# One ring of four PSUM banks instead of two rings of two, in a recurrent layer with a gated feed-forward

## What was changed

All four banks form one ring. One list, `bank_order`, holds every user in the order in which TensorE runs them, and the user at place r takes bank r mod 4 and waits for the eviction of the user at place r - 4, whatever its kind. The order of the work on each engine stays, and so do all waits for data.

```diff
-def gemm_order():
+def bank_order():
 
     for key in first_gated():
+        what, nb, mh, p = key
+        if mh == 0 and what == "gate":
+            for q in range(4 * p, 4 * p + 4):
+                yield ("xn", q)
+        if 2 <= mh < 14 and what == "up" and p == 0:
+            yield ("xn", 2 * mh + 4)
+            yield ("xn", 2 * mh + 5)
         yield key
...
     for tt in range(8):
+        yield ("conv", 0, tt)
         yield ("f2", 0, tt, 0)
+        yield ("ut", 0, tt)
...
     for i in range(NI):
         at = fillers(i)
+        more = i + 1 < NI
         for st in range(8):
             for k in range(2):
-                if (st, k) in at:
-                    yield at[st, k]
+                if more and k < len(units(st)):
+                    yield ("conv", i + 1, units(st)[k])
+                if more and st == 7:
+                    yield ("s", i + 1, k)
+                if more and k == 1 and st < 7:
+                    yield ("ut", i + 1, units(st)[0])
+                if more and k == 1 and st in (5, 6):
+                    yield ("wt", i + 1, st - 5)
+                yield at[st, k]
+            if more and len(units(st)) == 2:
+                yield ("ut", i + 1, units(st)[1])
+            yield ("y", i, st)
...
-        ps_g = [es.enter_context(nc.psum_tensor("ps_g%d" % k, [128, 512], F32)) for k in range(2)]
         ps_t = es.enter_context(nc.psum_tensor("ps_t", [128, 2048], F32))
-        ps_y = [es.enter_context(nc.psum_tensor("ps_y%d" % k, [128, 512], F32)) for k in range(2)]
+        ps_b = [es.enter_context(nc.psum_tensor("ps_b%d" % k, [128, 512], F32)) for k in range(4)]
...
         def bank(key):
-            return ps_y[use[key] % 2][:, :]
+            return ps_b[pos[key] % 4][:, :]
...
             def bank_free(key):
-                r = no[key]
-                if r >= 2:
-                    prev = order[r - 2]
-                    e.wait_ge(act_evac if taker[prev[0]] == "act" else dve_evac, taken[prev])
-                return ps_g[r % 2]
+                r = pos[key]
+                if r >= 4:
+                    prev = users[r - 4]
+                    if prev[0] == "s":
+                        e.wait_ge(scan_done, 2 * prev[1] + prev[2] + 1)
+                    elif prev[0] not in taker:
+                        e.wait_ge(ring_act, rtaken[prev])
+                    elif taker[prev[0]] == "act":
+                        e.wait_ge(act_evac, taken[prev])
+                    else:
+                        e.wait_ge(dve_evac, taken[prev])
+                return bank(key)
...
-            def ring_free(key):
-                k = use[key]
-                if k >= 2:
-                    prev = ring[k - 2]
-                    if prev[0] == "s":
-                        e.wait_ge(scan_done, 2 * prev[1] + prev[2] + 1)
-                    else:
-                        e.wait_ge(ring_act, rtaken[prev])
-                return bank(key)
...
             def conv(i, k):
-                ps = ring_free(("conv", i, k))
+                ps = bank_free(("conv", i, k))
```

More of the change, by code:

```diff
@@ L106, in gemm_order @@
     for tt in range(8):
+        yield ("conv", 0, tt)
         yield ("f2", 0, tt, 0)
-    for p in range(4):
-        yield ("x1", 2, p)
+        yield ("ut", 0, tt)
+    yield ("x1", 2, 0)
+    yield ("x1", 2, 1)
+    yield ("wt", 0, 0)
+    yield ("wt", 0, 1)
+    yield ("x1", 2, 2)
+    yield ("x1", 2, 3)
+    yield ("s", 0, 0)
+    yield ("s", 0, 1)
     for i in range(NI):
         at = fillers(i)
+        more = i + 1 < NI
         for st in range(8):
             for k in range(2):
-                if (st, k) in at:
-                    yield at[st, k]
+                if more and k < len(units(st)):
[10 more added lines that the diff above has]
+            yield ("y", i, st)
     for nb in range(1, NB):
         for mh in gated_rest(nb):
[L118 to L121, removed]
+            for what in ("gate", "up"):
+                for p in range(2):
+                    yield (what, nb, mh, p)
         for half in (1, 0):
@@ L127, in gemm_order @@
             yield ("e", q, half)
[L130 to L153, removed]
 def slab_order():
@@ L335, in build_nc @@
         block = es.enter_context(nc.Block())
-        order = list(gemm_order())
+        taker = {"x1": "act", "x2": "act", "gate": "act", "f2": "act", "up": "dve", "e": "dve"}
+        users = list(bank_order())
+        pos = {key: r for r, key in enumerate(users)}
+        order = [key for key in users if key[0] in taker]
         no = {key: r for r, key in enumerate(order)}
-        ring = list(ring_order())
+        ring = [key for key in users if key[0] not in taker]
         use = {key: k for k, key in enumerate(ring)}
@@ L342, in build_nc @@
         slab_no = {key: w for w, key in enumerate(slabs)}
-        taker = {"x1": "act", "x2": "act", "gate": "act", "f2": "act", "up": "dve", "e": "dve"}
         taken = {}
@@ L383, in hid_of @@
             return hid[:, 1024 * k:1024 * (k + 1)]
-        def e_bank(n):
-            return (ps_y[0], ps_y[1], ps_g[0], ps_g[1])[n % 4]
         def slab(w):
@@ L622, in in_proj @@
                 for k in range(NK):
-                    ins = e.matmul(ps[:, :], w[:, 128 * k:128 * (k + 1)],
+                    ins = e.matmul(ps, w[:, 128 * k:128 * (k + 1)],
                                    xnt[:, TOK * k + 512 * p:TOK * k + 512 * (p + 1)],
@@ L633, in gated @@
                     lo = TOK * k + 1024 * nb + 512 * p
-                    ins = e.matmul(ps[:, :], w[:, 128 * k:128 * (k + 1)], xnt[:, lo:lo + 512],
+                    ins = e.matmul(ps, w[:, 128 * k:128 * (k + 1)], xnt[:, lo:lo + 512],
                                    start=(k == 0), stop=(k == NK - 1))
@@ L667, in u_transpose @@
             def u_transpose(i, k):
-                ps = ring_free(("ut", i, k)).bitcast(BF16)
+                ps = bank_free(("ut", i, k)).bitcast(BF16)
                 e.wait_ge(ring_act, rtaken["conv", i, k])
@@ L675, in w_transpose @@
             def w_transpose(i, k):
-                ps = ring_free(("wt", i, k)).bitcast(BF16)
+                ps = bank_free(("wt", i, k)).bitcast(BF16)
                 e.wait_ge(w_done, i + 1)
@@ L683, in states @@
             def states(i, h):
-                ps = ring_free(("s", i, h))
+                ps = bank_free(("s", i, h))
                 if h == 0:
@@ L696, in outputs @@
             def outputs(i, st):
-                ps = ring_free(("y", i, st))
+                ps = bank_free(("y", i, st))
                 if st == 0:
@@ L720, in xn_transpose @@
             def xn_transpose(q):
-                ps = ring_free(("xn", q)).bitcast(BF16)
+                ps = bank_free(("xn", q)).bitcast(BF16)
                 e.wait_ge(xn_done, q + 1)
@@ L730, in down @@
                 for k in range(NH):
-                    ins = e.matmul(ps[:, :], hid_of(nb, k)[:, 128 * tt:128 * (tt + 1)],
+                    ins = e.matmul(ps, hid_of(nb, k)[:, 128 * tt:128 * (tt + 1)],
                                    wd[:, 512 * (NH * half + k):512 * (NH * half + k + 1)],
@@ L808, in tensor_program @@
                 for half in range(2):
[L809 to L816, removed]
+                    ps = bank_free(("e", q, half))
                     for k in range(NI):
-                        ins = e.matmul(e_bank(n)[:, :], xgc(s, k)[:, 128 * r:128 * (r + 1)],
+                        ins = e.matmul(ps, xgc(s, k)[:, 128 * r:128 * (r + 1)],
                                        wout(k)[:, 512 * half:512 * (half + 1)],
@@ L825, in take @@
                 e.wait_ge(gemm_done, no[key] + 1)
-                return ps_g[no[key] % 2][:, :]
+                return bank(key)
             def in_proj(key):
@@ L1086, in hid_evac @@
                 e.scalar_tensor_tensor(hid_of(nb, mh)[:, 512 * p:512 * (p + 1)],
-                                       ps_g[no[key] % 2][:, :], cns[:, 2:3], gat[:, lo:lo + 512],
+                                       bank(key), cns[:, 2:3], gat[:, lo:lo + 512],
                                        ALU.mult, ALU.mult).then_inc(dve_evac, 1)
@@ L1240, in vector_program @@
                         e.wait_ge(ex_done, n - 1)
-                    e.tensor_tensor(t, e_bank(n)[:, :], bob[:, cols], ALU.add).then_inc(dve_evac, 1)
+                    e.tensor_tensor(t, bank(("e", q, half)), bob[:, cols], ALU.add).then_inc(dve_evac, 1)
                     e.wait_ge(dve_evac, taken["e", q, half])
```

## The computation

```python
def layer(x):                                   # x: 16 x 2048 x 1024
    xn = layernorm(x)
    # recurrent branch, 2048 inner channels, 16 states each
    x1, x2 = split(xn @ in_proj_w.T + in_proj_b)
    u = silu(causal_conv4(x1) + conv_b)         # per channel, 4 taps
    dt = exp(log_dt); dA = exp(dt * exp(A_log)); dB = dt * B_param
    h_t = dA * h_(t-1) + dB * u_t               # over time, per channel and state
    y_t = sum_n(h_t * C_param)
    s = (y * silu(x2)) @ out_proj_w.T + out_proj_b
    # gated feed-forward, hidden 3072, int weights times 1/127
    f = (silu(xn @ wg.T) * (xn @ wu.T)) @ wd.T
    return x + s * silu(f)
```

## The kernel as it stood

| | before |
|---|---|
| time, median of 3 (range) | 1987.73 us (1987.23 to 1989.06) |
| the profiled execution's own time | 1994.92 us |
| its span, slowest core (all cores) | 1993.4 us (1980.2 to 1993.4) |
| granted TensorE clock of the cores | 0.995 to 0.998 |
| TensorE busy | 1922.4 us (96%) |
| VectorE busy | 910.1 us (46%) |
| ScalarE busy | 653.3 us (33%) |
| one dense eviction of `up` on VectorE | 751 ns |
| one dense eviction of `gate` on ScalarE | 687 ns |

### Profiler output for the unedited kernel

How to read it: one execution, slowest core, us unless ns; L and a number is a source line. 1 busy time by engine, 2 the same in 40 slices (tenths; PEclk the granted TensorE clock), 3 DMA queues, 4 the chain that set the end, 5 groups by cost and what they waited for, 6 DMA issues and landing times.

```text
span 1993.4 us, 40607 instructions; the slowest of 8 cores (1980.2 to 1993.4 us)
## 1 busy us (share of the span) xinstructions
PE 1922.4 (96%) x15360; PEld 898.1 (45%) x15360; DVE 910.1 (46%) x819; ACT 653.3 (33%) x1003; POOL 163.0 (8%) x292
## 2 busy tenths in 40 slices
PE   4999999999999999999999999999999999999998
PEld 2444444444444444444444444444444444444443
DVE  6852003687877778778773210122101221036565
ACT  3652223556665555555442111122111221100000
POOL 0113100000000000000002310122100110000000
PEclk9999999999999999999999999999999999999999
DMA  8979635576667666666727960477602555058993
GB/s 220 219 154 157 110 85 115 128 165 162 165 165 172 160 155 152 163 144 157 180 49 122 154 96 24 93 115 112 115 31 50 77 77 106 30 160 241 271 266 110
DMA packets 142393, 270.60 MB, mean 136 GB/s; under 512 B 20352, under 2 KB 75904, under 8 KB 140160
## 3 DMA queue, kind: packets, MB, share of 16 engines
q1 hardware_dynamic: 78656, 164.17, 31.9%
q0 software_dynamic: 47616, 75.52, 26.2%
q10 hardware_dynamic: 15936, 28.32, 4.1%
HBM read 281.46 MB, written 61.96 MB: 172 GB/s over the span
## 4 chain that ended last, share of the span: by engine, by line
PE 83%; SPq 7%; DMA 6%; issue 2%; DVE 1%; ACT 1%; DVEq 0%; ACTq 0%; POOLq 0%
PE ps_g L634 31%; PE ps_g L623 17%; PE ps_g L731 16%; PE ps_g L818 6%; PE ps_y L818 6%; DMA x1r<-x_dr 4%; SPq L446 3%; SPq L456 3%; DMA xin<-x 2%; PE ps_t L650 2%; PE ps_y L716 1%; PE ps_y L709 1%; PE ps_y L663 1%; PE ps_y L672 1%; SPq L485 1%
## 5 line engine op out<-in xcount | busy, mean ns | idle before, releaser
L634 PE MATMUL ps_g<-xnt,wsl 128*128 128x512 bf16 x3072 | 673.6, 381 | 10.3 <-ACT xnt L892 4.6
L623 PE MATMUL ps_g<-xnt,wsl 128*128 128x512 bf16 x2048 | 483.4, 380 | 4.4 <-issue 3.9
L634 PEld LDWEIGHTS ps_g<-xnt,wsl 128*128 128x128 bf16 x3072 | 299.2, 98 | 373.5 <-issue 22.6
L1086 DVE SCALAR_TENSOR_TENSOR hid<-ps_g,pack_sb,gat 128x512 bf16<-128x512 f32 x182 | 136.6, 751 | 613.3 <-PE ps_g L634 608.2
L1049 DVE TENSOR_TENSOR tsb<-ps_t,pbf_sb 128x2048 bf16<-128x2048 f32 x128 | 292.7, 2287 | 153.4 <-PE ps_t L650 153.2
L731 PE MATMUL ps_g<-wd,hid 128*128 128x512 bf16 x1456 | 318.7, 379 | 2.4 <-DVE hid L1086 2.4
L623 PEld LDWEIGHTS ps_g<-xnt,wsl 128*128 128x128 bf16 x2048 | 185.5, 98 | 218.9 <-issue 32.6
L853 ACT ACTIVATE gat<-ps_g,pack_sb 128x512 bf16<-128x512 f32 x192 | 131.5, 687 | 464.5 <-PE ps_g L634 464.4
L731 PEld LDWEIGHTS ps_g<-wd,hid 128*128 128x128 bf16 x1456 | 141.7, 98 | 174.5 <-issue 5.1
L908 ACT ACTIVATE gst<-ps_g,pack_sb 128x512 bf16<-128x512 f32 x64 | 44.0, 688 | 295.7 <-PE ps_g L731 295.7
L842 ACT ACTIVATE sx<-ps_g,pack_sb 128x512 bf16<-128x512 f32 x128 | 88.0, 687 | 154.4 <-PE ps_g L623 154.4
(11 more groups left out here) (68 smaller groups left out, 1186.9 us busy)
## 6 DMA issues: line engine op xcount, KB each, us to landing
x1r<-x_dr SPq DMA_DIRECT2D x512, 128.6 KB, 5.9
wsl<-wgr POOLq DMA_DIRECT2D x96, 256.0 KB, 4.4
wsl<-wur POOLq DMA_DIRECT2D x96, 256.0 KB, 4.4
x_dr<-x1h SPq DMA_DIRECT2D x128, 128.8 KB
xin<-x SPq DMA_DIRECT2D x32, 512.0 KB, 10.8
xg_dr<-yt SPq DMA_DIRECT2D x16, 1024.0 KB
wd<-wdt POOLq DMA_DIRECT2D x48, 256.0 KB, 6.7
xnt<-xg_dr SPq DMA_DIRECT2D x12, 1024.0 KB, 10.8
```

Source lines behind the costliest of these rows:

```text
L623: ins = e.matmul(ps[:, :], w[:, 128 * k:128 * (k + 1)], xnt[:, TOK * k + 512 * p:TOK * k + 512 * (p + 1)], start=(k == 0), stop=(k == NK - 1))
L634: ins = e.matmul(ps[:, :], w[:, 128 * k:128 * (k + 1)], xnt[:, lo:lo + 512], start=(k == 0), stop=(k == NK - 1))
L1086: e.scalar_tensor_tensor(hid_of(nb, mh)[:, 512 * p:512 * (p + 1)], ps_g[no[key] % 2][:, :], cns[:, 2:3], gat[:, lo:lo + 512], ALU.mult, AL ...
```

## A guess before measuring

TensorE was taken to bound the kernel, with only bank waits to win: 8.8 + 1.3 + 2.0, or 12 us, less 1 to 2 us for rows from DRAM. Forecast 1977 us, 8 times in 10 between 1971 and 1984.

## Measured

Run time went down by 0.57%.

| | before | after |
|---|---|---|
| time, median of all 5 runs | 1987.97 us | 1979.59 us |
| time, median of the undisturbed runs (5 before, 3 after) | 1987.97 us | 1976.21 us |
| ratio after to before, 95% interval | | 0.9943 (0.9922 to 0.9964) |
| the profiled execution's own time | 1994.92 us | 1976.21 us |
| its span, slowest core (all cores) | 1993.4 us (1980.2 to 1993.4) | 1974.7 us (1959.7 to 1974.7) |

The kernel is faster by 0.57%, 11 us by the ratio. In some runs, whatever the kernel, the cores of one die show a lower granted clock (two of the five after, at 2155.5 and 2251.65 us), so the ratios, and all times from here on, are of the other, undisturbed runs alone; of the changed kernel these took 1975.98 to 1979.59 us. Measured again beside later experiments, the same change gave 0.9924 (0.9894 to 0.9954).

A forecast was written before the change was run, and what follows sets the result against it.

The forecast's parts named there:

- That TensorE bounds the kernel and only waits can be won: Whole kernel: TensorE busy for 96% of the span, so only its waits for banks can be returned.
- The wait for the copy of u: Convolution after the step with two transposes of u: its 15 waits for ScalarE's copy, 8.8 us, all go.
- The wait for the scan: Wait of 1.8 us for the scan: falls on a dense group one Toeplitz product later, leaving perhaps 0.5 us; 1.3 us go.
- 2 us from the dense groups' waits for VectorE's hid (the eviction of `up`) and ScalarE's gate: Dense groups: of waits of 2.3 us for hid and 2.1 us for gate, about 2 us go, the rest in the start.
- 1 to 2 us taken back by rows from DRAM: Convolutions already wait 8.2 us for input rows; an earlier TensorE may wait longer there, taking back 1 to 2 us.
- That no wait across the two old rings would bind: New waits (dense group for y, y for a convolution): evictions lie at least a dense group ahead, none expected to bind.
- The other side: Rows take back all the saving, early xn transposes wait behind VectorE's evictions of up (24, 5 us): 1992 us; slower at 0.04.

## Afterwards

### Why the prediction was right, and where its terms were off

The kernel became faster because two kinds of bank waits of the convolutions went away. In one step of each channel block (step 4) the convolution waited for ScalarE's copy of the second u out of its bank; that step fell from 5.82 to 5.01 us, 11.2 us over the 15 places. The first convolution of a block waited for VectorE's scan; that gave 0.40 us in the median at the seam of two blocks (step 0, 5.52 to 5.12 us, some 4 us in all) and 1.4 us once ahead of the first output product. Together they are some 17 us on a core. Nothing else is needed to account for the gain: with the two rings of two kept and only these two convolutions of each block given banks of the dense ring, the mean over the eight cores fell by 15.5 us, and with the whole change, on the same chip, by 16.1 us; both took 0.9924 of the time before.

- **That TensorE bounds the kernel and only waits can be won** was right: TensorE's busy time is 1921.9 us after and 1922.4 us before.
- **The wait for the copy of u, all 8.8 us of it gone:** the mechanism was right, the size too small by 2.4 us (11.2). The list of waits counts idle time from the modelled end of the matmul ahead, and a matmul's tail covers 0.17 us of most waits. With this wait alone put back into the changed kernel the step took 5.71 us; with this convolution's bank alone moved in the kernel before, it took 5.01 us.
- **The wait for the scan, 1.8 us, of which 1.3 us go:** the term that was mis-sized most, 1.3 us for some 5.5. The row of 1.8 us is mostly one wait of 1.5 us ahead of the first output product, and it went whole (1.4 us); the dense group that the prediction expected to wait for the scan in its place shows no such wait. Most seams were left out of the sum: there the list puts some 0.3 us of idle time down to the scan, to the rows from DRAM or to nothing, and part of the loss was the convolution passing its other waits behind the scan's (with the bank's wait put last in the kernel before, the step took 5.26 us). The prediction took the list for a full account.
- **2 us from the dense groups' waits for VectorE's hid (the eviction of `up`) and ScalarE's gate:** not shown to have come. Their wait of 2.3 us for VectorE went, but two others came, a transpose of u behind VectorE's eviction of `up` (0.9 us) and a Toeplitz product behind VectorE's last one (1.5 us), 2.4 us in all. The waits for gate read 1.7 us in the mean of eight cores before, 1.2 and 0.6 us in two profiles of the changed kernel, and 1.2 us with the two convolutions moved.
- **1 to 2 us taken back by rows from DRAM:** not shown. These waits were 4.5 us in the mean of eight cores before, and 2.1 and 1.2 us in two profiles of the changed kernel. They went with the chip as much as with the kernel: 2.6 to 5.9 us in the three kernels profiled on one chip, 1.2 to 1.8 us in the three on another. No run here ties them to the change.
- **That no wait across the two old rings would bind** was nearly right: the transpose of u above waited 0.9 us, once, and in the start one transpose of xn waited 0.4 us for VectorE on some cores.
- **The other side (slower, by rows from DRAM and transposes of xn behind VectorE)** did not come.

The sum came out near the measured time because two errors met, and that is luck. The gain on a core was undersized, 12 us for some 17; and the time is that of the slowest of eight cores, which other delays choose. In the first profile after the change that was core 3, whose convolutions waited 4.8 us for rows and whose granted clock fell in four places of the block stage, to 0.50 in one; it gained 6.0 us (1980.7 to 1974.7) while core 0 gained 26.5 (1988.3 to 1961.8). Why the time fell by 0.57% in one measurement and by 0.76% in the other was not settled.

The Trainium skill says in "Perfetto Trace Analysis", section "Optimization Strategy", that a gap which repeats on the engine that should be saturated can mean too little PSUM for the next tile. This trace agrees in part: there were fifteen gaps of up to 0.64 us, and they went with another bank. But the PSUM was there all along: the dense ring had a bank free at both places, as the kernel with two convolutions moved shows.

### What to carry to other kernels

Look for the user that finds its bank still being read, and ask which bank is free at that moment; moving two convolutions of each block to the other ring gave as much as joining the rings (both 0.9924). Size such a wait by the distance between the same instructions in a step with it and one without, not by the list of waits, which here read 0.64 for 0.81 us and, on the page's core, named the scan at one of 14 seams. And where an instruction has several waits, put the one that is fulfilled last at the end: in the kernel before, with the bank's wait put behind the convolution's other waits and nothing else changed, that gave 0.23%.

### What the runs showed of the hardware

A wait that TensorE passes after a late one is not free. With a convolution's bank wait put behind its other waits in the kernel before, step 4 of a block, where one other wait had stood behind the late one, fell by 0.11 us (5.82 to 5.71); where two had stood behind it, the time fell by 0.26 us in the median at the seam of two blocks (5.52 to 5.26) and by 0.22 us ahead of the first output product (6.60 to 6.38).

One stall of some 3 us cost more than itself. In the changed kernel on core 3 TensorE stopped in the middle of a group of small matmuls, for nothing that the profile shows (timeline):

```profile
418.90 1.89 PE L617 MATMUL ps_b<-xnt,wsl 128*128 128x512 bf16 x8
420.72 0.35 PE L685 MATMUL ps_b<-u,wt 128*32 128x64 bf16 x22
424.24 0.35 PE L685 MATMUL ps_b<-u,wt 128*32 128x64 bf16 x10 [3.16 <-issue]
424.61 3.57 PE L617 MATMUL ps_b<-xnt,wsl 128*128 128x512 bf16 x8
```

The granted clock (the number behind the counts of POOL) in the stretches around it:

```profile
415.00:420.00 5.00, 4.91 (x99) 2.75 (x98) 1.85 (x3) 3.32 (x5) 0.00 (x0) 1.00 1.05 207
420.00:425.00 5.00, 1.81 (x38) 0.74 (x37) 2.84 (x3) 0.69 (x1) 0.00 (x0) 0.82 0.92 220
425.00:430.00 5.00, 5.00 (x52) 1.80 (x50) 0.92 (x1) 1.31 (x3) 0.00 (x0) 0.50 0.26 86
430.00:435.00 5.00, 5.00 (x71) 2.42 (x64) 4.49 (x2) 2.60 (x5) 0.00 (x0) 1.00 0.44 106
```

After 3.16 us of idle time the clock stood at 0.50, the lower of its two levels (1.2 of 2.4 GHz), and the next dense group took 3.57 us in place of 1.89. Such stalls are in the kernels before and after alike (one of 2.9 us on the slowest core before), at different places from core to core. What stops TensorE there was not tried.
